# Expert rows in 26 steps of 256 and 7 steps of 128 in a mixture-of-experts layer

**Trace summary.** The page is one execution under the profiler, slowest core; times in us unless marked ns, Lnnn a source line. Parts: engine busy times, 40 slices in busy tenths (PEclk is TensorE's granted clock), DMA queues, the critical chain, the costliest instruction groups (busy, mean ns, idle before and its releaser), DMA issues.

```text
span 1429.0 us, 24061 instructions
## 1 busy us (share of the span) xinstructions
PE 1386.2 (97%) x8045; PEld 1219.4 (85%) x8045; DVE 859.3 (60%) x1521; ACT 762.1 (53%) x1195; POOL 406.0 (28%) x506
## 2 busy tenths in 40 slices
PE   7999999999999999979999999999999999999995
PEld 5888888888888888868899999999999989899994
DVE  6555554554555554756666767676766666666762
ACT  6888723323232322445665756566666666665751
POOL 3333321122222122332233232322232222322322
PEclk9999999999999999989999999999999999999998
DMA  9999754455555443471963263553323534423222
GB/s 361 395 393 380 279 118 132 122 117 136 131 133 131 106 119 109 139 188 46 296 160 62 51 171 63 177 136 92 52 59 70 162 54 118 119 51 66 45 51 37
DMA packets 105460, 201.04 MB, mean 141 GB/s; under 512 B 21648, under 2 KB 43920, under 8 KB 105408
## 3 DMA queue, kind: packets, MB, share of 16 engines
q1 hardware_dynamic: 80720, 141.79, 32.6%
q0 software_dynamic: 24688, 58.58, 18.3%
HBM read 263.99 MB, written 32.80 MB: 208 GB/s over the span
## 4 chain that ended last, share of the span: by engine, by line
PE 49%; DMA 4%; issue 2%; POOL 1%; DVE 1%; SPq 1%; ACT 0%; POOLq 0%; DVEq 0%; ACTq 0%
PE bank L1208 16%; PE bank L1210 16%; PE bank L1209 16%; PE bank L1331 2%; DMA out_rows<-y_sb,list_y 1%; DMA list_g<-lists 1%; DMA x_g<-xln,list_g 1%; DMA list_e<-lists 0%; POOL lists L561 0%; DMA lists<-pay,slot 0%; SPq L464 0%; DMA x_g<-xln,list_e 0%; DMA be_sb<-be_in 0%; ACT bank L829 0%; POOL x_g L587 0%
## 5 line engine op out<-in xcount | busy, mean ns | idle before, releaser
L1208 PE MATMUL bank<-xe_hi,w_hi 128*128 128x256 f32 x1056 | 299.7, 284 | 1.4 <-DVE xe_lo L1089 1.4
L1209 PE MATMUL bank<-xe_lo,w_hi 128*128 128x256 f32 x1056 | 299.4, 284 | 0.0
L1210 PE MATMUL bank<-xe_hi,w_lo 128*128 128x256 f32 x1056 | 299.3, 283 | 0.0
L1208 PE MATMUL bank<-zs,a_hi 128*128 128x512 f32 x676 | 268.0, 396 | 0.6 <-DVE a_lo L921 0.6
L1210 PE MATMUL bank<-zs,a_lo 128*128 128x512 f32 x676 | 264.1, 391 | 0.0
L1209 PE MATMUL bank<-zs,a_hi 128*128 128x512 f32 x676 | 263.0, 389 | 0.0
L1082 DVE TENSOR_TENSOR w_lo<-w_raw,w_hi 128x1024 fp32r<-128x1024 f32 x128 | 156.6, 1224 | 136.9 <-ACT w_hi L813 136.7
L813 ACT ACTIVATE w_hi<-w_raw 128x1024 fp32r<-128x1024 f32 x128 | 135.7, 1061 | 162.4 <-PE bank L1210 128.5
L1208 PE MATMUL bank<-w_hi,h_hi 128*128 128x512 f32 x528 | 208.9, 396 | 0.0
L1210 PE MATMUL bank<-w_hi,h_lo 128*128 128x512 f32 x528 | 205.9, 390 | 0.0
L1208 PEld LDWEIGHTS bank<-xe_hi,w_hi 128*128 128x128 f32 x1056 | 203.2, 192 | 3.1 <-DVE xe_lo L1089 1.8
(11 more groups left out here) (166 smaller groups left out, 2021.0 us busy)
## 6 DMA issues: line engine op xcount, KB each, us to landing
w_raw<-we_in SPq DMA_DIRECT2D x256, 512.0 KB
row_in<-adj_in SPq DMA_DIRECT2D x52, 832.0 KB, 6.8
a_raw<-adj_t_in SPq DMA_DIRECT2D x156, 256.0 KB, 3.2
x_in<-x_in SPq DMA_DIRECT2D x52, 256.0 KB, 4.9
be_sb<-be_in POOLq DMA_DIRECT2D x32, 256.0 KB, 3.5
out_rows<-x_in POOLq DMA_DIRECT2D x26, 256.0 KB, 3.3
xln<-x_n POOLq DMA_DIRECT2D x26, 256.0 KB, 4.3
a_raw<-adj_t_in SPq DMA_DIRECT2D x26, 128.0 KB, 2.9
```

The source lines that it names most:

```text
L1208: pe.matmul(dst, a_h, b_h, start=start, stop=False)
L1209: pe.matmul(dst, a_h, b_l, start=False, stop=False)
L1210: return pe.matmul(dst, a_l, b_h, start=False, stop=stop)
```

**Starting point.**

- time, median of 3 runs: 1429.96 us (1429.23 to 1431.95)
- span of the profiled execution: 1429.0 us
- PE busy: 1386.2 us, 97%
- PEld (weight loads) busy: 1219.4 us, 85%
- DVE busy: 859.3 us, 60%
- ACT busy: 762.1 us, 53%
- POOL busy: 406.0 us, 28%
- DMA: 201.04 MB, mean 141 GB/s

**Reference program.**

```python
def ffn(x, gw1, gb1, gw2, gb2, we1, be1, we2, be2):   # x: layer-normed rows
    gate_logits = jax.nn.relu(xf @ gw1 + gb1) @ gw2 + gb2
    gate_weights = jax.nn.softmax(gate_logits, axis=-1)
    top_w, top_idx = jax.lax.top_k(gate_weights, 2)
    top_w = jax.nn.softmax(top_w, axis=-1)
    combine = combine.at[jnp.arange(T)[:, None], top_idx].add(top_w)
    for e in range(8):
        h = jax.nn.gelu(xf @ we1[e] + be1[e], approximate=False)   # we1[e]: 512 x 1024
        y = h @ we2[e] + be2[e]                                    # we2[e]: 1024 x 512
        out = out + combine[:, e:e + 1] * y
```

**Modification.** The steps are now of two sizes. 26 steps take 256 rows as before. Seven steps, numbers 8, 12, 16 ... 32, take 128 rows. Each expert's rows are counted in units of 128; the small steps take the odd units, and where there are fewer odd experts than small steps, they take halves of further pairs. In a small step the turned rows are stationary and 512 columns of the layer-one weights move; the result, with rows on partitions, is copied to SBUF by VectorE (`s_h`) and turned by eight transposes on TensorE (`turn_small`), and GELU then reads it as before, in pieces of 128 columns. Layer two of a small step is that of one tile of rows instead of two. In all steps, the weighting of a step's result (`weigh`) moves to the end of that step in VectorE's order, ahead of the last piece of the next layer-two weights, and it waits for all of the former step's adds. The loops over the steps hold four steps in their bodies and run six times, with the steps before and after them written out; `schedule` grows from 22 to some 60 operations. The last step is a small one, and its layer two is no longer run tile by tile.

```diff
-STEPS = (TOP_K * NP + E * (S_ROWS - 1)) // S_ROWS
+N_UNIT = (TOP_K * NP + E * (P - 1)) // P
+N_SMALL = E - 1
+N_BIG = (N_UNIT - N_SMALL) // SJ
+STEPS = N_BIG + N_SMALL
+assert SJ == 2 and (N_UNIT - N_SMALL) % SJ == 0
 EARLY = 2
...
+N_LEFT = N_BIG - EARLY
+N_LOOK = N_LEFT + N_SMALL
+LEAD = 6
+GROUP = 4
+SMALL_AT = 2
+N_LOOP = N_SMALL - 1
+SMALL = [s >= LEAD and (s - LEAD) % GROUP == SMALL_AT for s in range(STEPS)]
+assert sum(SMALL) == N_SMALL and LEAD + N_LOOP * GROUP + SMALL_AT + 1 == STEPS
...
+Step = namedtuple("Step", "n row small nth")
+def tiles_of(small):
+    return 1 if small else SJ
+def step_of(s):
+    return Step(s, sum(tiles_of(v) for v in SMALL[:s]), SMALL[s], sum(SMALL[:s]))
+def step_in(it, k):
+    first = step_of(LEAD + k)
+    more = step_of(LEAD + GROUP + k)
+    return Step(it * GROUP + first.n, it * (more.row - first.row) + first.row, first.small, it + first.nth)
...
+            def gelu_small(st, hf):
+                hb = bank[4 + hf]
+                act.wait_ge(be1_ld, 16 * weights(st.n) + 16)
+                act.wait_ge(h_ready, HC * st.n + 4 * hf + 4)
+                for k in range(4):
+                    act.activation(hb[:, k * P:(k + 1) * P], hb[:, k * P:(k + 1) * P], ACT.Gelu,
+                                   bias=be1_sb[:, 4 * hf + k:4 * hf + k + 1]).then_inc(gelu_done, 1)
+                act.wait_ge(gelu_done, HC * st.n + 4 * hf + 4)
+                act.activation(h_hi[:, 4 * hf:4 * hf + 4, 0:P], hb[:, :].rearrange("p (k n) -> p k n", k=4),
+                               ACT.Copy).then_inc(h_hi_done, 2)
+            def step(st, nxt=None):
+                if st.small:
+                    if nxt is not None:
+                        w1_split(nxt, 0, st)
+                    gelu_small(st, 0)
+                    gelu_small(st, 1)
+                    if nxt is not None:
+                        xe_split(nxt)
+                        for m in range(1, 4):
+                            w1_split(nxt, m, st)
+                else:
                     for m in range(4):
-                        w2_split(s + 1, m, False)
...
+            def h_rest_small(st, hf):
+                dve.wait_ge(h_hi_done, 4 * st.n + 2 * hf + 2)
+                dve.tensor_tensor(h_lo[:, 4 * hf:4 * hf + 4, 0:P],
+                                  bank[4 + hf][:, :].rearrange("p (k n) -> p k n", k=4),
+                                  h_hi[:, 4 * hf:4 * hf + 4, 0:P].bitcast(F32), ALU.subtract).then_inc(h_lo_done, 2)
+            def copy_small(st, hf):
+                dve.wait_ge(sh_ready, 2 * st.nth + hf + 1)
+                dve.tensor_copy(s_h[:, hf * 512:(hf + 1) * 512], bank[2 + hf][:, :]).then_inc(sc_done, 1)
+            def step(st, nxt=None):
+                if st.small:
+                    copy_small(st, 0)
+                    w2_rest(st, 3)
+                    if nxt is not None:
+                        w1_rest(nxt, 0)
+                    copy_small(st, 1)
+                    h_rest_small(st, 0)
+                    h_rest_small(st, 1)
+                    if nxt is not None:
+                        xe_rest(nxt)
+                        for m in range(1, 4):
+                            w1_rest(nxt, m)
+                else:
                     for m in range(4):
-                        w2_rest(s + 1, m)
+                        h_rest(st, m)
+                        if nxt is not None:
+                            w1_rest(nxt, m)
+                    if nxt is not None:
+                        xe_rest(nxt)
+                if nxt is not None:
+                    for m in range(3):
+                        w2_rest(nxt, m)
+                weigh(st)
+                if nxt is not None and not nxt.small:
+                    w2_rest(nxt, 3)
...
+            def turn_small(st, hf):
+                pe.wait_ge(sc_done, 2 * st.nth + hf + 1)
+                for k in range(4):
+                    last = pe.transpose(bank[4 + hf][:, k * P:(k + 1) * P],
+                                        s_h[:, hf * 512 + k * P:hf * 512 + (k + 1) * P], ident[:, :])
+                last.then_inc(h_ready, 4)
+            def hidden_small(st):
+                pe.wait_ge(h_lo_done, 4 * st.n)
+                for hf in range(2):
+                    cols = slice(hf * 512, (hf + 1) * 512)
+                    pe.wait_ge(w1_lo_done, 4 * weights(st.n) + 2 * hf + 2)
+                    for d in range(DC):
+                        last = three(bank[2 + hf][:, :], xe_hi[:, d, 0:P], xe_lo[:, d, 0:P],
+                                     w1_hi[:, d, cols], w1_lo[:, d, cols], d == 0, d == DC - 1)
+                        if hf == 1 and d == 1:
+                            turn_small(st, 0)
+                    last.then_inc(sh_ready, 1)
+            def outward(st, k, tiles):
                 if k % 2 == 0:
-                    pe.wait_ge(w2_lo_done, 4 * weights(s) + k // 2 + 1)
-                    pe.wait_ge(h_lo_done, 4 * s + k // 2 + 1)
+                    pe.wait_ge(w2_lo_done, 4 * weights(st.n) + k // 2 + 1)
+                    pe.wait_ge(h_lo_done, 4 * st.n + k // 2 + 1)
                 for jj in tiles:
                     last = three(bank[6 + jj][:, :], h_hi[:, k, jj * P:(jj + 1) * P], h_lo[:, k, jj * P:(jj + 1) * P],
                                  w2_hi[:, k, :], w2_lo[:, k, :], k == 0, k == HC - 1)
                     if k == HC - 1:
                         last.then_inc(ye_ready, 1)
-                    elif k % 2 and jj == SJ - 1:
+                    elif k % 2 and jj == tiles[-1]:
                         last.then_inc(w2_used, 1)
-            def step(s, nxt):
-                pe.wait_ge(xe_lo_done, SJ * s + SJ)
+            def step(st, nxt=None):
+                pe.wait_ge(xe_lo_done, st.row + tiles_of(st.small))
+                if st.small:
+                    hidden_small(st)
+                else:
+                    for k in range(HC):
+                        hidden(st, k)
+                if nxt is not None:
+                    transpose_xe(nxt)
+                if st.small:
+                    turn_small(st, 1)
+                pe.wait_ge(yw_done, st.row)
                 for k in range(HC):
-                    hidden(s, k)
-                if nxt:
-                    transpose_xe(s + 1, False)
-                pe.wait_ge(yw_done, SJ * s)
-                if nxt:
-                    for k in range(HC):
-                        outward(s, k)
-                else:
-                    for jj in range(SJ):
-                        for k in range(HC):
-                            outward(s, k, (jj,))
-            transpose_xe(0, True)
+                    outward(st, k, range(tiles_of(st.small)))
...
+            for s in range(1, LEAD):
+                step(step_of(s), step_of(s + 1))
+            with pe.Fori(0, N_LOOP) as it:
+                for k in range(GROUP):
+                    step(step_in(it, k), step_in(it, k + 1))
+            for s in range(LEAD + N_LOOP * GROUP, STEPS):
...
+                link(dve.tensor_scalar(odd_i[:, :], tiles_i[:, :], 1, None, ALU.bitwise_and))
...
+                past_o, pick_o = past[:, 0:N_SMALL, :], past_t[:, 0:N_SMALL, :]
+                link(dve.tensor_tensor(past_o, cum_o[:, :].unsqueeze(1).to_broadcast([P, N_SMALL, E]),
+                                       s_k[:, :].unsqueeze(2).to_broadcast([P, N_SMALL, E]), ALU.is_le))
+                link(dve.tensor_reduce(odd_e[:, :], past_o, AX.X, ALU.add))
+                link(dve.tensor_tensor(pick_o, cols8[:, :].unsqueeze(1).to_broadcast([P, N_SMALL, E]),
+                                       odd_e[:, :].unsqueeze(2).to_broadcast([P, N_SMALL, E]), ALU.is_equal))
+                link(dve.tensor_tensor(pick_o, pick_o, tiles_f[:, :].unsqueeze(1).to_broadcast([P, N_SMALL, E]),
+                                       ALU.mult))
...
+                s_at = LEAD + SMALL_AT
+                link(dve.tensor_tensor(s_r[:, s_at:STEPS:GROUP, 0], odd_r[:, :], s_b[:, N_LEFT:N_LOOK, 0], ALU.add))
+                link(dve.tensor_tensor(s_r[:, s_at:STEPS:GROUP, 1], odd_e[:, :], s_b[:, N_LEFT:N_LOOK, 1], ALU.add))
+                link(dve.tensor_copy(s_r[:, EARLY:s_at, 0:2], s_b[:, 0:s_at - EARLY, :]))
+                for g in range(GROUP - 1):
+                    link(dve.tensor_copy(s_r[:, s_at + 1 + g:STEPS:GROUP, 0:2],
+                                         s_b[:, s_at - EARLY + g:N_LEFT:GROUP - 1, :]))
+                link(dve.memset(s_r[:, 0:EARLY, 0:2], 0.0))
```

More of the change, by code:

```diff
@@ L20 @@
 from contextlib import ExitStack
+from collections import namedtuple
 F32 = mybir.dt.float32
@@ L147, in build @@
         e_hot = at("e_hot", [P, E], F32)
[L148 to L153, removed]
-        s_r = at("s_r", [P, STEPS, 3], F32)
+        e_row = at("e_row", [P, N_LOOK], F32)
+        s_k = at("s_k", [P, N_SMALL], F32)
+        s_q = at("s_q", [P, N_LOOK], F32)
+        past = at("past", [P, N_LOOK, E], F32)
+        past_t = at("past_t", [P, N_LOOK, E], F32)
```

(160 more changed lines are left out.)

209 lines of the change are left out of this document (126 added, 83 removed).

**Effect.** Run time went down by 3.1%.

| | before | changed |
|---|---|---|
| time, median | 1430.83 us (1429.23 to 1431.95) | 1386.22 us (1383.68 to 1390.67) |
| ratio | | 0.9691, 95% interval 0.9674 to 0.9709 |
| span of the profiled execution | 1429.0 us | 1385.5 us |
| PE busy | 1386.2 us, 97% | 1320.5 us, 95% |
| PE instructions | 8045 | 7401 |

A forecast was written before the change was run, and what follows sets the result against it. TensorE, busy throughout the expert steps, was taken to set the time. From 1430 us, less 73 for small steps, plus 8 for schedule, 7 for the small-step chain and 2 for loop bodies: 1374 us, range 1363 to 1393.

The forecast's parts named there:

- A small step takes 13.0 us, seven save 73 us: TensorE in expert steps: 48 matmuls 11.0 us plus transposes make about 13.0 us; seven steps save 7 x 10.4 = 73 us.
- Schedule adds 8 us, all of it on the path: Scheduling chain ahead of step 2's gather: some 38 more operations at about 0.2 us add 8 us, all exposed.
- 1 us per small step for the chain of copy, transposes, GELU and splits: Inside small steps: chain nearly covered, ScalarE splitting ahead of GELU, VectorE overfull; 1 us each, 7 us in all.
- The reloads fit, as 16 us each are asked for most of a step ahead: Weight loads at extra expert changes: 4.2 MB each at 263 GB/s takes 16 us, asked for early, should fit.
- the rival that I named: Loads late at short steps: half of each 16 us exposed at 14 changes, +112 us, 1486 us; slower at all: chance 0.04.
- 2 us for the larger loop bodies: Loops over the expert steps: their larger bodies were put at a cost of 2 us in all.

**Why the prediction was right, and where a step of it missed.**

The change made the kernel 44.6 us faster (1430.8 to 1386.2), where 1374 us was forecast with a range of 1363 to 1393.

**Main cause of the outcome.** Seven of the 33 expert steps take 128 rows instead of 256, and TensorE, which was busy without a gap in such steps, needs 13.1 us for one instead of 23.3. With the transposes of the rows left out that takes 73.7 us off. The weight reloads gave 22.4 of them back and the longer schedule with what lies ahead of step 3 another 9.4; the end is 1.6 us shorter, which makes 43.5 us between the two profiled executions. With the reloads left out six small steps ran at that length and the last at 13.3, and the changed kernel took 1363.8 us. About three quarters of the measured saving come from the rows left out and a quarter from making them stationary: with the weights stationary in the small steps, as in the large ones, the kernel took 1399.6 us beside 1433.3 for the one before and 1386.2 for the changed one.

**"A small step takes 13.0 us, seven save 73 us": held.** The trace shows 13.1 us, and 70.6 us saved over seven. Not counted was that each step ahead of a small one turns half the rows, 7 x 0.44 = 3.1 us.

**"Schedule adds 8 us, all of it on the path": held.** The chain of VectorE operations that works out the steps grew from 5.9 to 13.9 us, and TensorE's wait for the rows of step 2 from 2.8 to 10.3. The kernel before with 37 operations added to that chain and nothing else took 7.6 us longer, with a wait of 10.5 us for the same rows.

**"1 us per small step for the chain of copy, transposes, GELU and splits": mis-sized, and put down to the wrong thing.** With the reloads left out a small step takes 13.05 to 13.09 us and that chain costs nothing until the last step, where PE waits 0.8 us. What costs are the expert changes.

**"The reloads fit, as 16 us each are asked for most of a step ahead": this step failed.** Around the small step that starts at 1094.3 us, its layer-two weights are asked for 9.6 us before it starts and the next step's layer-one weights 5 us later. Together they move for 16 us, as forecast, but the step is 13.1 us long and the next change follows at once, and from 1089 to 1098 us the DMA engines are full. The 2 KB list of the next rows, asked for between the two, lands 7.3 us later, and the rows are fetched only then. The four small steps that take another expert than the step ahead, and the large steps behind them, lose 22.4 us, and leaving the reloads out takes 22.4 us off the time. Asking for the 2 KB list of the next rows ahead of the layer-two weights took waits for rows from 13.8 to 3.6 us, raised those for the copied hidden tile from 3.1 to 12.1, and left the time at 1387.1 us; in the longest of those waits (5.1 us) the copy stood behind a VectorE operation that waited 4.05 us for 256 KB of biases, loaded beside the weights. With the reloads of one layer alone the time was 1369.9 (layer one) or 1373.8 us (layer two). So the rival that I named, reloads exposed at the short steps, was real at a fifth of its price, for two reasons the trace shows: seven reloads meet a small step or the one behind it, not 14, and the longest wait that remains is 3.9 us, not 8. Which transfer comes last differs from step to step, and how much of the loss is bytes, ring order or the engines' fixed order stays open.

**"2 us for the larger loop bodies": nothing of it.** Steps on both sides of the loops' jumps are 23.31 us.

The sum: 73 forecast against 73.7 measured for the steps, 8 against 7.6 to 9.4 for the schedule, 9 against 22.4 for all other losses. The miss of 12 us is that last term. Its nearness to the forecast is in part luck: the 9 us stood for the chain inside the small steps and for larger loop bodies, which cost next to nothing, and made up for part of the reloads, for which the sum held nothing. Without them it would have given 1365 us, 21 too few.

**What to carry to other kernels.**

When a step is made shorter, first ask what was hidden behind its old length: here reloads of 4.2 MB cost nothing while every step was 23.3 us long and 22.4 us around steps of 13.1, so that three tenths of the 73.7 us taken off TensorE came back as waits and slower work. Test a suspected order of transfers by moving one and looking at all waits, as the same lateness can come up under another name. When few rows are left, stream the wide operand and hold the narrow one, if turning the result is cheap: 24 matmuls of 512 columns and 8 transposes took 6.5 us (4.08 + 0.35 + 1.47 + 0.60, in a small step without waits) where 96 of 128 columns took 10.7.

**What the hardware showed.**

- Halving a matmul's columns from 256 to 128 brought the starts only from 0.120 to 0.111 us apart (10.67 us for 96), with weight loads at the same distance. The Trainium skill, page "TensorE: Matmul & The Clock Gate", section "LDWEIGHTS (loading the stationary operand)", gives the columns loaded divided by 1.2 in ns, 107 ns for 128; the trace agrees to 4 ns, with 111 between starts.
- A wait can cost more than its length. Behind the wait of 3.86 us in step 21 the granted clock was 0.50 (1.2 GHz, from 2.4) for the next window of 4 us and 0.78 for one more, and the layer two that followed took 12.91 instead of 11.01 us. Behind a wait of 2.70 us in step 9 it took 12.60, behind one of 2.30 in step 25 it stayed at 11.01. Of the 22.4 us, 15.9 are waits; most of the rest is work at the lower clock.
- A 2 KB transfer landed 7.3 us after it was asked for behind 2.1 MB of weights on the same queue, 1.8 us when it was asked for just ahead of them, and 1.6 us where no weights were moving.
